# A text encoder in four queues: another order of a step, one transposition for two heads' maxima, closing norms inside the last layer

## Chip, cores, metric

The kernel runs on one core of a Trainium2 chip. The metric is the time of one execution on the device, in microseconds. Beside the median of some runs there is one profiled execution; all rows below are from it.

## The reference, cut to the text layers

The whole kernel computes three convolutions on 64 images, a text encoder on 64 token sequences of 77, an attention over both and a layer of experts. The change is in the text encoder alone: four layers, width 64, eight heads of eight, a hidden layer of 256. Note that k and v come from the same weights.

```python
x = emb[tokens] + positional_encoding(Sq, D)[None]
for i in range(L):                                        # L = 4
    q = (x @ Wq[i] + bq[i]) ...                           # 8 heads of 8
    k = (x @ Wv[i] + bv[i]) ...
    v = (x @ Wv[i] + bv[i]) ...
    attn = softmax(einsum("bhqd,bhkd->bhqk", q, k) / sqrt(8))
    y = (attn @ v) @ Wo[i] + bo[i]
    x = x + layer_norm(y, ln1_g[i], ln1_b[i])
    h = gelu(x @ W1[i] + b1[i])
    y = h @ W2[i] + b2[i]
    x = x + layer_norm(y, ln2_g[i], ln2_b[i])
return layer_norm(x, fin_g, fin_b)
```

## The kernel before, in words

The convolutions run first, then the text layers (`text_branch`), then attention and experts; each stage begins when the one before has ended on all engines.

**Tiling.** The 64 sequences go in 16 quads of four samples. A quad's rows are held as 77 partitions by 4 x 64 elements of `h_txt`. One quad in one layer is a unit of work q, so there are N = 64 units; units of the same quad are U = 16 apart.

**Stages of a unit.** x is cut into two parts for exact products (`hi_x`, `cut_x`), transposed (`turn_x`), copied out of PSUM (`set_xT`) and projected to k, q and v. k and q exist in two halves t = 0, 1 (four groups of 32 rows each, one head of half t in each group): `project_k(q, t)`, `lo_k`, `cut_k`, `split_k`; `project_q`, `lo_q`, `cut_q`; `project_v`, `set_v`. Then per sample b: `score`; `find_max` (the negative maximum of each head, written into `mpad`); `turn_max` (transposition of `mpad` into `maxT`); `join_max` (the transposed maxima are added to q as one more row, which meets a row of ones in k); `score_t` (scores again, transposed and with the maximum taken off); `exp`; `weigh`. Per pair of samples: `copy_outs`, `turn_outs`, `normalise_o`. Per quad: `turn_o`, `set_oT`, `project_o`, the first norm (`square_a`, `sum_squares_a`, `power_a`, `scale_a`, `shift_a`, `sum_a`), `cut_f`, `turn_f`, `set_fT`, `up(q, 1)`, `up(q, 0)`, two Gelus (`gelu`), `down`, the second norm (`square_y` to `sum_y`).

**Order.** Every engine has a list written out by hand, `step(n)`, of what it does in step n for units n, n-1, n-2 and so on: TensorE 30 entries, VectorE 21, ScalarE 18, GpSimd 8. Engines run their lists strictly in order and meet by semaphores. Two banks of PSUM (`work[0]`, `work[1]`) serve all projections and transpositions of quads in turn; a use waits until the use before it in that bank has been read (`take`). For example `project_v` uses the bank that `up(n-5, 1)` used before, and so waits for its Gelu.

**The end.** The closing norm of a quad is `fin(q)` on three engines (VectorE: statistics; GpSimd: power; ScalarE: four Identity activations; VectorE: `fin_gains`; GpSimd: `fin_add`). fin(0) is run near the end of the loop over steps, the other 15 behind it, mixed with what the last two units have left.

## Time and profile before

| | |
|---|---|
| median of 3 runs | 2341.99 us (2332.95 to 2347.82) |
| profiled execution | 2335.49 us, span 2333.3 us |
| TensorE busy (PE) | 2118.2 us, 91% |
| VectorE (DVE) | 1652.9 us, 71% |
| ScalarE (ACT) | 1356.3 us, 58% |
| GpSimd (POOL) | 991.5 us, 42% |
| granted clock of TensorE, mean | 0.921 |

Busy shares are means over stages that have different limits; the text layers are two fifths of the span. A granted clock of 1.00 is 2.4 GHz, of 0.50 it is 1.2 GHz; values between are means over a stretch. In rows of the timeline, "xN" is the number of instructions that one row merges, and what stands in brackets is the idle time before it and what ended it.

### The profile page before, as it was taken

To read this page: it belongs to the slowest core of one execution; us is meant where nothing else is said; L and a number is where in the kernel's file an instruction comes from. 1 tells how busy PE (TensorE), PEld (TensorE's weight loads), DVE (VectorE), ACT (ScalarE), POOL (GpSimd) and SP (SyncE) were. 2 spreads that over 40 slices of the span, in tenths; PEclk is the share of its full clock that TensorE was granted. 3 is DMA by queue.
4 is the path that set the end of the run, shared out by engine and by line. 5 is a ranking of instruction groups with operands and counts; after the bars stand their busy time and mean duration, and the time that the engine had idled before them with its cause. 6 is when DMAs were issued, how large, how long until landed. Compare 5 with 4: busy or idle time off the path is not lost. (4 is left out here: it accounts for less than half of the span.)

```text
span 2333.3 us, 58591 instructions
## 1 busy us (share of the span) xinstructions
PE 2118.2 (91%) x20593; PEld 1661.5 (71%) x20593; DVE 1652.9 (71%) x4963; ACT 1356.3 (58%) x2778; POOL 991.5 (42%) x1522
## 2 busy tenths in 40 slices
PE   6999999955999999999999998199999996999998
PEld 5999999954777777777777776166666664665665
DVE  4655555435587777777777786668888875888888
ACT  2222222211588778787888886466666665666663
POOL 4333333211355555555555554733333324443342
PEclk8999999975599999999999997589999996999999
DMA  3000003000000000000000000000000000000000
GB/s 92 15 14 13 13 13 81 12 1 0 2 3 2 2 2 3 2 2 2 3 2 3 2 3 2 0 2 2 2 2 2 2 2 3 10 9 9 9 9 11
DMA packets 38893, 21.13 MB, mean 9 GB/s; under 512 B 28697, under 2 KB 38041, under 8 KB 38555
## 3 DMA queue, kind: packets, MB, share of 16 engines
q1 hardware_dynamic: 38654, 17.97, 3.1%
q8 instruction: 147, 2.41, 0.4%
q14 instruction: 92, 0.75, 0.1%
HBM read 14.60 MB, written 3.36 MB: 8 GB/s over the span
## 5 line engine op out<-in xcount | busy, mean ns | idle before, releaser
L452 PE MATMUL im_c<-im_a_hi,im_w 128*128 128x256 f32 (+2 forms) x1920 | 427.8, 317 | 14.5 <-POOL im_a_lo L362 14.5
L452 PEld LDWEIGHTS im_c<-im_a_hi,im_w 128*128 128x128 f32 x1920 | 321.0, 190 | 31.6 <-POOL im_a_lo L362 14.7
L452 PE MATMUL im_c<-im_a_lo,im_w 128*128 128x256 f32 (+2 forms) x960 | 303.1, 316 | 0.0
L932 DVE TENSOR_REDUCE tx_mpad<-tx_scores 77x8 fp32r<-77x616 f32 x256 | 202.1, 789 | 18.6 <-PE tx_maxT L1407 18.3
L1241 ACT ACTIVATE tx_PT<-tx_scores_t 77x624 f32<-77x624 f32 x256 | 174.2, 681 | 29.6 <-PE tx_scores_t L1421 28.6
L356 POOL TENSOR_TENSOR im_rstd<-im_var_eps,im_power 128x4 f32<-128x4 f32 x64 | 68.6, 1072 | 283.2 <-DVE im_var_eps L291 283.2
L452 PEld LDWEIGHTS im_c<-im_a_lo,im_w 128*128 128x128 f32 x960 | 182.6, 190 | 8.4
L285 DVE BATCH_NORM_STATS2 im_stats<-im_h 128x6 f32<-128x128 f32 (+1 forms) x192 | 47.6, 302 | 190.7 <-ACT im_h L397 111.1
L2398 PE MATMUL ex_y<-ex_wd,ex_H_hi 128*128 128x512 f32 (+1 forms) x512 | 172.6, 418 | 0.0
L1106 POOL TENSOR_TENSOR tx_KB<-tx_KF,tx_half_rows 128x624 fp32r<-128x624 f32 x128 | 157.1, 1227 | 34.5 <-PE tx_scores_t L1421 24.7
L1787 DVE TENSOR_REDUCE at_mpad<-at_scores 128x4 fp32r<-128x820 f32 (+1 forms) x128 | 129.4, 1011 | 43.3 <-PE at_scores L2007 43.2
L391 ACT ACTIVATE im_a_hi<-im_normed 128x192 fp32r<-128x192 f32 (+1 forms) x192 | 63.0, 348 | 138.3 <-DVE im_normed L309 136.5
L2287 DVE TENSOR_REDUCE ex_summed<-ex_weighted 128x64 f32<-128x512 f32 (+1 forms) x128 | 135.4, 1058 | 4.4
L1873 POOL TENSOR_TENSOR at_xs<-at_z,at_xs 128x128 fp32r<-128x128 f32 x64 | 29.2, 456 | 246.0 <-ACT at_xs L1890 246.0
L1922 ACT ACTIVATE at_PT<-at_scores_t 128x824 f32<-128x824 f32 (+1 forms) x128 | 109.6, 856 | 30.9 <-PE at_scores_t L2030 27.0
L1437 PE MATMUL tx_out_bank<-tx_PT,tx_V 128*25 128x78 f32 x4096 | 124.9, 241 | 1.4 <-ACT tx_PT L1241 0.8
L1421 PEld LDWEIGHTS tx_scores_t<-tx_QP,tx_KB 64*77 64x77 f32 x2048 | 95.3, 149 | 42.3 <-issue 24.7
L1421 PE MATMUL tx_scores_t<-tx_QP,tx_KB 64*77 64x78 f32 x2048 | 124.2, 247 | 0.0
L1597 POOL TENSOR_TENSOR ex_rstd<-ex_var_eps,ex_power 128x2 f32<-128x2 f32 x64 | 44.5, 696 | 183.0 <-DVE ex_var_eps L1562 183.0
L1130 POOL TENSOR_TENSOR tx_a_rstd<-tx_a_sums,tx_power 77x4 f32<-77x4 f32 x64 | 64.9, 1014 | 132.5 <-DVE tx_a_sums L970 132.5
L362 POOL TENSOR_TENSOR im_a_lo<-im_normed,im_a_hi 128x192 fp32r<-128x192 f32 (+1 forms) x192 | 93.5, 516 | 52.4 <-ACT im_a_hi L391 52.4
L1232 ACT ACTIVATE tx_qk_lo<-tx_work,tx_cols_all,tx_lo_rows 128x312 fp32r<-128x312 f32 x128 | 78.1, 610 | 60.3 <-PE tx_work L1370 57.6
(314 smaller groups left out, 5829.2 us busy)
## 6 DMA issues: line engine op xcount, KB each, us to landing
im_x<-x SPq DMA_DIRECT2D x16, 384.0 KB, 3.4
out<-h SPq DMA_DIRECT2D x32, 64.0 KB
tx_toks<-x_txt SPq DMA_DIRECT2D x1, 1925.0 KB
im_raw<-L_tok_conv_w SPq DMA_DIRECT2D x1, 1280.0 KB, 8.6
out<-h SPq DMA_DIRECT2D x32, 38.5 KB
im_raw<-L_tok_conv_w SPq DMA_DIRECT2D x1, 960.0 KB, 4.6
im_raw<-L_tok_conv_w SPq DMA_DIRECT2D x1, 640.0 KB, 5.8
tx_raw_W<-L_txt_W SPq DMA_DIRECT2D x2, 256.0 KB, 6.5
```

Source lines behind the costliest of these rows:

```text
L362: last = pool.tensor_tensor(a_lo[c][:, par, b, :, 2:2 + J], normed[:, b, 0:cols * J].rearrange("p (d j) -> p d j", d=cols), a_hi[c][:, par ...
L452: last = pe.matmul(acc[:, :, d0:d1], w[c][:, slot, part], img[:, b0_:b1_, d0 + shift:d1 + shift, kj:kj + J], start=opens, stop=closes)
L932: dve.tensor_reduce(mpad[0:R].rearrange("p t (g m r) -> p g t m r", g=PAIRS, r=GROUP)[:, :, :, :, 3 * DH], scores[0:R, :, 0:WIDE].rearrang ...
L1106: pool.tensor_tensor(KB[:, q % 2, t], KF[:, t].bitcast(F32).unsqueeze(1).broadcast_to([P, 2, QW]), half_rows[:].unsqueeze(2).broadcast_to( ...
L1232: act.activation(qk_lo[:, t], bank(f"q{t}")[:, 0:QW], ACT.Identity, bias=col(q, 2 + t), scale=lo_rows[:, 0:1]).then_inc(q_lo_[t], 1)
L1241: act.activation(PT[0:R, b % 2], scores_t[0:R, :, 0:WIDE], ACT.Exp, scale=SCALE)\
L1421: last = pe.matmul(scores_t[0:R, g, at:at + SP_TXT], k, QP[rows, b % 2, t], start=True, stop=True)
L1437: last = pe.matmul(outT[GROUP * j:GROUP * j + V_COLS, b % 2], v, PT[:, b % 2, j // 2, at:at + SP_TXT], start=t == 0, stop=t == TENSORS - 1)
L1787: dve.tensor_reduce(mpad[0:n, tile].rearrange("p t (j r) -> p j t r", r=A_GROUP)[:, :, :, 3 * A_DH], scores[0:n, :, 0:WIDE].rearrange("p j ...
L1922: act.activation(PT[0:n, tile], scores_t[0:n, :, 0:WIDE], ACT.Exp, scale=SCALE).then_inc(exped, 1)
L2287: dve.tensor_reduce(summed[0:n, tile], weighted[0:n, tile].rearrange("p e d -> p d e"), AX.X, ALU.add)\
L2398: last = pe.matmul(acc, h[:, slot, half, at:at + n], wd[:, part, half, 0:WIDE], start=False, stop=half == HALVES - 1 and h is H_lo)
```

## The change

- **Order.** All four lists `step(n)` are written anew. Much of it lies one unit later now: TensorE takes `turn_x`, `project_k` and `project_q` of unit n-1 in step n (before, `turn_x`, both `project_k` and `project_q(n, 1)` were of unit n), the second norm is of unit n-6 on VectorE, ScalarE and GpSimd (before n-5). On ScalarE the Gelus are no longer neighbours: `copy_outs(n-3, 1)` stands between them. TensorE's list ends with `project_v`, `turn_outs`, `down`.
- **Maxima.** `mpad` has one plane of 128 columns, not two. The maximum of half 0 goes to row 24 of each group of 32, that of half 1 to row 25, and k has its row of ones at 24 in half 0 and at 25 in half 1. So one transposition per sample turns both, and `join_max` reads the one result twice. The set-up makes one more step function for it.
- **Closing norms.** `fin` of quad q follows `step` as soon as its last unit is done: on VectorE from step 54 on, one each step, on GpSimd and ScalarE a step later, with `fin_gains` and `fin_add` two norms behind; `fin_yn` has three buffers, not two. There is no list of left-overs behind the loops any more; the loops are longer (73 steps, 70 on TensorE).

The diff, with the lists cut to the new side where the old one is in the kernel above:

```diff
-        mpad = sb("mpad", [R, TENSORS, P], F32R)
+        mpad = sb("mpad", [R, P], F32R)
...
-                    for k, edge in enumerate((DH, 2 * DH, 3 * DH, 3 * DH + 1)):
+                    for k, edge in enumerate((DH, 2 * DH, 3 * DH, 3 * DH + 1, 3 * DH + 2)):
...
-                    dve.tensor_tensor(steps[:, 4:5], steps[:, 2:3], steps[:, 3:4], ALU.subtract).then_inc(masks, 1)
-                    dve.wait_ge(masks, 11)
+                    dve.tensor_tensor(steps[:, 5:7], steps[:, 2:4], steps[:, 3:5], ALU.subtract).then_inc(masks, 1)
+                    dve.wait_ge(masks, 12)
...
-                                      steps[:, 4:5].unsqueeze(1).broadcast_to([P, LAYERS, 2]), ALU.add)\
+                                      steps[:, 5:7].unsqueeze(1).broadcast_to([P, LAYERS, TENSORS]), ALU.add)\
...
-        fin_yn, fin_var_eps, fin_rstd = sb("fin_yn", [R, 2, QUAD, D]), sb("fin_var_eps", [R, 2, QUAD]), sb("fin_rstd", [R, 2, QUAD])
+        fin_yn, fin_var_eps, fin_rstd = sb("fin_yn", [R, 3, QUAD, D]), sb("fin_var_eps", [R, 2, QUAD]), sb("fin_rstd", [R, 2, QUAD])
...
-        maxT = p.psum(ctx, "tx_maxT", [P, TENSORS, SP_TXT])
+        maxT = p.psum(ctx, "tx_maxT", [P, SP_TXT])
...
@@ find_max
-                        dve.tensor_reduce(mpad[0:R].rearrange("p t (g m r) -> p g t m r", g=PAIRS, r=GROUP)[:, :, :, :, 3 * DH],
+                        dve.tensor_reduce(mpad[0:R].rearrange("p (g m r) -> p g r m", g=PAIRS, r=GROUP)[:, :, 3 * DH:3 * DH + TENSORS],
...
@@ join_max
-                        dve.tensor_tensor(QP[:, b % 2, :, 0:R], maxT[:, :, 0:R], QF[:, q % 2, :, b, 0:R].bitcast(F32),
-                                          ALU.add).then_inc(q_set, 1)
+                        dve.tensor_tensor(QP[:, b % 2, :, 0:R], maxT[:, 0:R].unsqueeze(1).broadcast_to([P, TENSORS, R]),
+                                          QF[:, q % 2, :, b, 0:R].bitcast(F32), ALU.add).then_inc(q_set, 1)
...
@@ VectorE
                 def step(n):
+                    normalise_o(n - 4, 1)
+                    scale_y(n - 6)
+                    join_max(n - 3, 3)
+                    find_max(n - 2, 0)
+                    sum_squares_y(n - 6)
+                    cut_k(n - 1, 1)
+                    scale_a(n - 4)
+                    find_max(n - 2, 1)
+                    join_max(n - 2, 0)
+                    cut_q(n - 1, 1)
+                    cut_k(n - 1, 0)
+                    sum_squares_a(n - 4)
                     find_max(n - 2, 2)
+                    normalise_o(n - 3, 0)
                     join_max(n - 2, 1)
+                    cut_q(n - 1, 0)
+                    sum_y(n - 6)
+                    find_max(n - 2, 3)
                     set_v(n - 1)
                     join_max(n - 2, 2)
                     sum_a(n - 4)
...
-                for n in range(N + 2):
+                for n in range(N + 9):
                     step(n)
+                    last = n - (N - U) - 6
+                    if 0 <= last < U:
+                        fin(last)
+                    if 2 <= last < U + 2:
+                        fin_gains(last - 2)
...
@@ GpSimd
                 def step(n):
                     cut_f(n - 5)
+                    shift_y(n - 6)
+                    shift_a(n - 4)
+                    power_y(n - 6)
                     split_k(n - 1, 1)
+                    split_k(n - 1, 0)
                     cut_x(n)
                     power_a(n - 4)
...
+                for n in range(N + 9):
                     step(n)
+                    last = n - (N - U) - 7
+                    if 0 <= last < U:
+                        fin(last)
+                    if 2 <= last < U + 2:
+                        fin_add(last - 2)
...
@@ ScalarE
                 def step(n):
+                    square_y(n - 6)
+                    set_xT(n - 1)
+                    exp(n - 3, 1)
+                    set_oT(n - 4)
+                    lo_k(n - 1, 1)
+                    hi_x(n)
+                    square_a(n - 4)
+                    exp(n - 3, 2)
+                    lo_q(n - 1, 1)
+                    lo_k(n - 1, 0)
                     copy_outs(n - 3, 0)
                     exp(n - 3, 3)
                     set_fT(n - 5)
                     lo_q(n - 1, 0)
                     gelu(n - 5, 1)
+                    copy_outs(n - 3, 1)
                     gelu(n - 5, 0)
                     exp(n - 2, 0)
...
+                for n in range(N + 9):
                     step(n)
+                    last = n - (N - U) - 7
+                    if 0 <= last < U:
+                        fin(last)
...
@@ TensorE: turn_max
-                        for t in range(TENSORS):
-                            last = pe.transpose(maxT[:, t, 0:R], mpad[0:R, t].bitcast(F32), ident[0:R, 0:R])
-                        last.then_inc(max_turned, 1)
+                        pe.transpose(maxT[:, 0:R], mpad[0:R].bitcast(F32), ident[0:R, 0:R]).then_inc(max_turned, 1)
...
                 def step(n):
+                    turn_x(n - 1)
+                    turn_max(n - 3, 3)
+                    score_t(n - 3, 1)
+                    score(n - 2, 0)
+                    project_k(n - 1, 1)
+                    turn_o(n - 4)
+                    weigh(n - 3, 0)
+                    turn_max(n - 2, 0)
+                    project_o(n - 4)
+                    score_t(n - 3, 2)
+                    score(n - 2, 1)
+                    project_q(n - 1, 1)
+                    project_k(n - 1, 0)
+                    weigh(n - 3, 1)
+                    score_t(n - 3, 3)
+                    score(n - 2, 2)
                     turn_f(n - 5)
+                    turn_max(n - 2, 1)
                     project_q(n - 1, 0)
+                    turn_outs(n - 3, 0)
                     up(n - 5, 1)
                     score_t(n - 2, 0)
+                    score(n - 2, 3)
+                    weigh(n - 3, 2)
+                    weigh(n - 3, 3)
                     up(n - 5, 0)
+                    turn_max(n - 2, 2)
                     project_v(n - 1)
                     turn_outs(n - 3, 1)
                     down(n - 5)
...
-                for n in range(N + 3):
+                for n in range(N + 6):
                     step(n)
```

## Rows read from the trace of the kernel before

**Rows 1.** Windows: stretch, length, busy us of each engine, granted clock (PEclk).

```profile
632.14:1410.85 778.71, 749.88 (x10500) 594.27 (x10500) 608.03 (x1681) 632.40 (x1160) 439.62 (x522) 0.96 0.01 2
1410.85:1501.03 90.18, 47.08 (x538) 37.56 (x536) 56.88 (x276) 52.35 (x120) 54.30 (x79) 0.63 0.01 1
1343.74:1382.46 38.72, 37.18 (x544) 29.23 (x544) 31.38 (x87) 32.63 (x61) 22.75 (x27) 1.00 0.01 2
720.02:734.40 14.38, 13.94 (x181) 11.21 (x182) 10.55 (x29) 10.94 (x21) 7.58 (x9) 0.88 0.01 3
642.54:720.02 77.48, 74.40 (x1087) 58.48 (x1087) 62.77 (x174) 65.28 (x121) 45.50 (x54) 1.00 0.01 2
```

**Rows 2.** Timeline of PE (start, us): transpositions of quads 5 and 63.

```profile
632.14 0.51 PE L1337 MATMUL tx_work<-ident,tx_xs 77*128 77x77 f32 x4
...
1410.85 0.44 PE L1337 MATMUL tx_work<-ident,tx_xs 77*128 77x77 f32 x4
```

**Rows 3.** Waits in the steady part: us in total, times, longest.

```profile
PEld tx_work L1380 <- issue: 28.4, 58, 0.5
...
PEld tx_scores L1396 <- DVE tx_mpad L932: 17.0, 59, 0.4
```

**Rows 4.** Timeline of one step, PE weight loads.

```profile
1357.59 0.20 PEld L1407 LDWEIGHTS tx_maxT<-ident,tx_mpad 77*128 77x128 f32 x2
1357.71 0.22 PEld L1445 LDWEIGHTS tx_out_bank<-ident,tx_oU 128*77 128x77 f32 x2
...
1360.50 0.30 PEld L1361 LDWEIGHTS tx_work<-tx_xT,tx_w_all 128*128 128x128 f32 x2
1360.76 0.39 PEld L1345 LDWEIGHTS tx_work<-ident,tx_o_rows 77*64 77x64 f32 x4
...
1363.91 0.30 PEld L1361 LDWEIGHTS tx_work<-tx_xT,tx_w_all 128*128 128x128 f32 x2
1364.40 0.35 PEld L1421 LDWEIGHTS tx_scores_t<-tx_QP,tx_KB 64*77 64x77 f32 x8 [0.19 <-issue]
...
1366.36 0.30 PEld L1370 LDWEIGHTS tx_work<-tx_xT,tx_w_all 128*128 128x128 f32 x2
```

**Rows 5.** Timeline of the same step, ACT.

```profile
1356.80 0.30 ACT L1247 ACTIVATE tx_oU<-tx_out_bank 128x156 f32<-128x156 f32 x1
...
1358.41 0.69 ACT L1241 ACTIVATE tx_PT<-tx_scores_t 77x624 f32<-77x624 f32 x1
...
1366.96 0.61 ACT L1232 ACTIVATE tx_qk_lo<-tx_work,tx_cols_all,tx_lo_rows 128x312 fp32r<-128x312 f32 x1 [0.80 <-PE tx_work L1370]
1367.59 1.28 ACT L1268 ACT_TABLE_LOAD   x1
1368.89 0.93 ACT L1268 ACTIVATE tx_HT<-tx_work,tx_cols_all 128x312 f32<-128x312 f32 x2
```

**Rows 6.** Timeline near the end: sums on DVE, with and without POOL beside them.

```profile
1456.52 0.72 POOL L1123 TENSOR_TENSOR tx_y_shifted<-h,tx_rows_all 77x256 f32<-77x256 f32 x1
1456.58 1.33 DVE L978 SCALAR_TENSOR_TENSOR h<-tx_a_scaled,tx_a_rstd,tx_a_shifted 77x64 f32<-77x64 f32 x4 [1.12 <-POOL tx_a_rstd L1130]
...
1474.71 0.87 DVE L1003 SCALAR_TENSOR_TENSOR h<-tx_y_scaled,tx_y_rstd,tx_y_shifted 77x64 f32<-77x64 f32 x4 [1.15 <-POOL tx_y_rstd L1137]
```

**Rows 7.** Timeline: the last closing norm on DVE, POOL and ACT.

```profile
1495.67 0.59 DVE L1018 BATCH_NORM_STATS2 tx_stats<-h 77x6 f32<-77x64 f32 x4
...
1497.02 1.01 POOL L1148 TENSOR_TENSOR tx_fin_rstd<-tx_fin_var_eps,tx_power 77x4 f32<-77x4 f32 x1 [0.18 <-DVE tx_fin_var_eps L1030]
1497.67 0.42 DVE L1010 TENSOR_TENSOR tx_fin_yn<-tx_fin_yn,tx_fin_g 77x256 f32<-77x256 f32 x1 [0.72 <-ACT tx_fin_yn L1276]
...
1498.34 1.43 ACT L1276 ACTIVATE tx_fin_yn<-h,tx_neg_mean_rstd,tx_fin_rstd 77x64 f32<-77x64 f32 x4 [0.71 <-POOL tx_neg_mean_rstd L1150]
...
1500.31 0.72 POOL L1141 TENSOR_TENSOR h<-tx_fin_yn,tx_fin_b 77x256 f32<-77x256 f32 x1 [1.33 <-DVE tx_fin_yn L1010]
```

**Rows 8.** The page's slices (58.3 us each): granted clock in tenths.

```profile
PEclk8999999975599999999999997589999996999999
```

More of the change, by code:

```diff
@@ L1490, in step @@
+                    weigh(n - 3, 2)
+                    weigh(n - 3, 3)
                     up(n - 5, 0)
-                    weigh(n - 3, 3)
+                    turn_max(n - 2, 2)
                     project_v(n - 1)
-                    score(n - 2, 3)
-                    turn_max(n - 2, 2)
                     turn_outs(n - 3, 1)
                     down(n - 5)
-                    turn_x(n)
-                    weigh(n - 2, 0)
-                    score_t(n - 2, 1)
-                    turn_max(n - 2, 3)
@@ L1501, in step @@
-                    project_k(n, 1)
-                    turn_o(n - 3)
-                    score_t(n - 2, 2)
-                    weigh(n - 2, 1)
-                    project_o(n - 3)
-                    project_q(n, 1)
-                    score(n - 1, 0)
-                    turn_outs(n - 2, 0)
-                    project_k(n, 0)
-                    score_t(n - 2, 3)
                 pe.wait_ge(outs_cleared, 6)
-                for n in range(N + 3):
+                for n in range(N + 6):
```

111 lines of the change are left out of this document (7 added, 104 removed).

## The prediction

> **What bounds the kernel now.** I read the windows view first, to find the stage, then TensorE's timeline inside it, then the waits, and last the timelines of the three other engines for one step. The stage in question is the text layers. From the transposition of quad 5 (632.14 us) to that of quad 63 (1410.85 us) lie 58 steps in 778.71 us; from there to the end of the text stage there are 90.18 us more [rows 1, 2]. In the steady part TensorE is busy 749.88 of 778.71 us, ScalarE 632.40, VectorE 608.03, GpSimd 439.62 [rows 1]. TensorE leads, but all but GpSimd are above three quarters, so an order that makes TensorE denser soon meets ScalarE.
>
> Three steps at the full clock take 38.72 us, 12.91 each; a step with a fall of the clock takes 14.38 at a granted 0.88 [rows 1]. 58 steps at 12.91 are 748.6, so the falls cost 30.1 us in all, some 20 of them at 1.47. They come while TensorE is busy 13.94 of 14.38 us, so no long pause of the engine stands behind them [rows 1].
>
> In the steady part TensorE waits for two things worth counting: the weights of project_v sit 28.4 us in 58 steps (0.49 each), which ends when the Gelu has freed the bank, and those of score 17.0 us in 59 (0.29) for the maxima of the sample before [rows 3]. The rest of a step is issue. There, what follows what has a price: after a projection of 312 columns a full-height operation follows 0.26 us later (project_k to turn_o, 1360.50 to 1360.76), but an operation on 64 rows follows 0.49 later (project_k to score_t, 1363.91 to 1364.40, with 0.19 of idle time) [rows 4].
>
> **The step, part by part (rows of one step at the full clock).** Start: 12.91 us.
> Waits removed: project_v stands later behind the Gelu and each find_max has more between it and its score: -0.78 (0.49 + 0.29) [rows 3].
> Order of TensorE: four projections are followed by a 64-row or 32-column operation now (project_q 1, project_k 0, up 1, up 0), two in the new order (project_k 0 by weigh, up 1 by score_t): 2 x 0.23 = -0.46. The transposition of sample 3 now stands before score_t, which I price the same: +0.23 [rows 4].
> Transpositions: four fewer per step. Two take 0.12 us from start to start of what follows, and their weight loads 0.20 [rows 4]; one is therefore worth 0.06 to 0.10. I take 0.075, near the start spacing, as TensorE's starts set the step: -0.30. On VectorE find_max writes the same eight columns and join_max the same 154, so I put both at no change; a broadcast read of PSUM is in no row, and 0.1 us either way on each of four would lie in VectorE's 2.4 us of idle time (12.91 less 31.38 / 3) [rows 1].
> New waits: I laid TensorE's new order out with these spacings (turn_x at 0, project_k 1 at 1.5, project_o 2.8, project_k 0 4.5, turn_f 6.1, project_q 0 6.6, up 0 9.3, project_v 9.7, down 10.6) and put each producer in its own engine's order against it. Nearly all are ready in time, but with margins of 0.1 to 0.3 us. Four seem to arrive about 0.1 late: project_o after set_oT, project_k 0 after scale_a, turn_f after cut_q 1, project_q 0 after cut_k 0. Each holds all that is queued behind it on TensorE: +0.4, an estimate (0 if none is late, 1.0 if each is late by 0.25).
> Sum: 12.91 - 0.78 - 0.46 + 0.23 - 0.30 + 0.40 = **12.0 us**. Bounds: 11.6 without new waits, 12.6 with the late ones.
>
> One chain has no slack left. From project_q 0 to the score_t of the next step that waits for exp(n-2, 0), ScalarE runs lo_q, the load of the Gelu's table, two Gelus with a copy between, the load of Exp's table, and exp. By rows: 1366.36 to 1369.82 for the first part (3.46), then 0.30 + 1.28 + 0.69: 5.7 us [rows 4, 5]. In the new order TensorE has about 5.6 us of pieces between the same two points. So the two agree, and whatever is added to this chain lengthens the step one for one.
>
> The row of the load shows 1.28 us, and the Gelu starts 1.30 after the load's start [rows 5]. The Trainium skill, "ScalarE: Activation LUTs", section "What ACT_TABLE_LOAD costs", counts 1.28 for the load and 1.38 more for a drain, 2.66 for each switch. By that rule ScalarE would need 10.88 + 2.76 = 13.6 us in a step that took 12.91, so the trace does not agree; if the new order did expose the drain, the step would be near 14.7, which is the slow rival's price below.
>
> VectorE has a second price. The four sum operations of one quad take 0.87 us by themselves (1474.71), and 1.33 where GpSimd's shift_y runs beside them (1456.58 and 1456.52) [rows 6]. In the new order sum_y starts about where GpSimd has cut_x and power_a. The extra 0.46 falls mostly into the wait of find_max(n-2, 3) behind it, and I count 0.1 of it in the 0.4 above. The Trainium skill, "SBUF — State Buffer", section "SBUF: two separate sides", calls the port pair of these two engines an exclusive lock that the loser waits for; the row agrees (+0.46 beside an instruction of 0.72).
>
> **The four terms, against the profiled execution (2335.5 us, span 2333.3; the median of the runs is 2342.0, 0.3% above).**
> a) Steps from quad 5 up to the first closing norm, 48: 48 x (12.0 - 12.9) = **-43** (bounds -62 and -14).
> b) Steps with closing norms that still have a full load, 10. One norm costs VectorE 1.35 us for statistics (1495.67 to 1497.02, where GpSimd goes on with them) and 0.42 for gains, ScalarE 1.43, GpSimd 1.01 and 0.72 for power and add [rows 7]. GpSimd hides its share (22.75 / 3 = 7.6 of 12.9 us busy), and the moved fin waits there stand behind power_a, the last piece of its step. On ScalarE the norm, with its wait for GpSimd's scale, stands right after exp, ahead of square_y and set_xT; behind set_xT wait project_k and with it all projections. On VectorE it stands ahead of normalise_o and scale_y, behind which turn_o waits, and find_max. ScalarE and VectorE pay side by side, so I count once, 1.2 of the 1.43: 13.2. Floor: ScalarE's 10.88 + 1.43 = 12.3, and VectorE's 10.46 + 1.77 = 12.2 [rows 1, 7]; ceiling 14.2, with both engines late and two collisions of 0.46. 10 x (13.2 - 12.9) = **+3** (-6 and +13).
> c) The end. Now: 90.2 us from turn_x(63) [rows 1]. x_new of quad 63 is there at 1475.58, 64.7 after it [rows 6]; the other 25.5 us, up to 1501.03, are norms. In the new order only the last norm is left then: from its statistics to the end of GpSimd's last add, 1495.67 to 1501.03, 5.4 us [rows 7]. Six norms stand on VectorE within the 64.7 (by the code), and the granted clock of the whole end is 0.63 [rows 1]; I take 58 (52 to 66, as the norms still share these steps). 58 + 5.4 = 63: **-27** (-33 and -18).
> d) The falls of the clock, now 30.1 us. Rows don't say why one step has a fall and the next none: the six steps from 642.54 on ran at 1.00 throughout, one of three such stretches in the 58 steps, and the order was the same [rows 1]. With another order and length of a step they can go or come. I take a third of them to stay: **-20** (-30 if none stays, +10 if there are a third more).
> The start I leave as it is (4 us either way): slices 10 and 11 of the page, 525 to 642 us, are at half the clock [rows 8], and up to turn_x(5) the same operations run in the same depth of pipeline. One more VectorE instruction in the set-up is 0.2 us.
> Sum: -43 + 3 - 27 - 20 = -87; 2335.5 - 87 = **2248 us**.
>
> **Rivals.**
> 1. The chain through both table loads is longer than the rows say, by 0.6: the step is 12.6, a closing step 13.8, no fall is saved: -14 + 9 - 24 = -29, 2306 us. For it: 5.7 against 5.6, and a semaphore hop at each piece. Against: the hops are already in the row's starts.
> 2. Slower: the copy between the two Gelus, or a square after them, costs one more pair of loads, or the loads last twice as long; the place is the same chain, the price 2.6 us, the step 14.6. 48 x 1.7 + 10 x 3.0 - 20 = +92: 2427. It decides from 13.6 us a step (1.6 on the chain), where 58 x 0.65 less 27 and the clock's nothing is over 1%. Against it: copies, squares and Identity run under both tables now, with two loads in a step [rows 5].
> 3. The clock: a fall in every step, at 1.47. 48 x 0.6 + 10 x 1.8 - 27 - 30 = -10: 2325, no change that can be told. For it: over long stretches every second step has a fall now, and no row excludes the other. Against it: the three stretches without one.
> 4. The norms don't leave the end: if each of the last steps waits for its norm in turn, c) is -8 and the time 2267, inside my range.
>
> **How the numbers follow.** Forecast 0.60, rival 1 0.22, rivals 2, 3 and 4 0.06 each. The bounds of the forecast's terms together run from 2200 to 2330 (with the start); they hardly all fall on one side. 2205 to 2318 leaves out rivals 2 and 3, part of rival 1's upper side, and little else. About 1% (23 us) is what a measurement here tells from none, so the line is at 2318: faster 0.60 + 0.06 + three quarters of 0.22 = 0.82; within 0.11; slower 0.07.
>
> **What the changed profile would show.** project_v twice 12.0 us apart at the full clock (right: 11.6 to 12.6); TensorE's idle time before project_v and before score gone; one transposition of tx_mpad per sample, 256; two table loads a step; steps of 13 us and more from the first bn_stats on, with set_xT waiting behind four Identity activations; under 70 us from turn_x(63) to the last add; fewer stretches at 0.88. I am wrong if ScalarE or VectorE shows no idle time at 12.6 or more, or if set_xT is what TensorE waits for in every step.

## The result, and the profile after

The changed kernel takes 2231.98 us (median of four runs, 2217.75 to 2242.49) against 2338.98 for the kernel before: a ratio of 0.9536, interval 0.9473 to 0.9598. The profiled execution took 2217.75 us, 117.7 less than the one shown before; it is the fastest of the four, 14 us below their median. Every ratio here is one of means of runs in the chip's fast state, so it can differ a little from the quotient of the medians beside it, and one slow run of the fifth experiment (2404.71 us) is not in its ratio. The forecast was 2248. The total fits, but the terms do not: the steps gained 72 us where 43 were forecast, the norms inside the steps cost more than they save where a gain was forecast, and the start, put at nothing, came to 17 us.

The windows view of the changed kernel (columns as in [rows 1]): quads 5 to 54, quads 54 to 63, the end of the text stage; then one full step at the full clock, and two of the steps with a closing norm.

```profile
615.18:1176.34 561.16, 546.70 (x8677) 446.45 (x8675) 518.85 (x1422) 530.65 (x981) 369.12 (x441) 1.00 0.01 3
1176.34:1310.24 133.90, 122.92 (x1597) 102.25 (x1595) 112.98 (x359) 110.38 (x213) 84.31 (x106) 0.80 0.01 2
1310.24:1382.41 72.17, 54.53 (x529) 44.95 (x527) 44.98 (x177) 42.17 (x89) 40.63 (x56) 0.54 0.01 2
1154.86:1166.30 11.44, 11.16 (x178) 9.10 (x178) 10.48 (x29) 10.72 (x21) 7.40 (x9) 1.00 0.01 1
1206.42:1218.38 11.96, 11.42 (x180) 9.23 (x179) 11.33 (x31) 10.83 (x21) 8.26 (x11) 0.98 0.01 3
1218.38:1237.05 18.67, 16.46 (x180) 14.04 (x179) 14.30 (x51) 14.05 (x29) 10.95 (x15) 0.65 0.00 1
```

In the kernel before the same two long stretches are these; together they are the first row of [rows 1].

```profile
632.14:1293.19 661.05, 636.80 (x8872) 505.17 (x8871) 513.84 (x1420) 534.40 (x980) 371.41 (x441) 0.95 0.01 2
1293.19:1410.85 117.66, 113.08 (x1632) 89.10 (x1631) 94.19 (x262) 98.00 (x180) 68.21 (x82) 0.99 0.01 2
```

Line by line, before to after: quad 5 starts 17.0 us earlier (632.14 to 615.18); 49 steps fall from 661.05 to 561.16, -99.9; the nine closing steps rise from 117.66 to 133.90, +16.2; the end falls from 90.18 to 72.17, -18.0; all that follows the text is 1.2 us longer. The 49 steps split further. A step at the full clock was 12.91 [rows 1] and is 11.44, and 49 x 1.47 is 72. The other 28 are the falls of the clock: the stretch before had 0.95 of the clock, the one after has 1.00 (28 is 19 falls at the 1.47 of a fall before, by [rows 1]). In the page's slices the dip stands in the closing steps now, with 98777 where [rows 8] has 97589:

```profile
PEclk8999999985699999999998775799999978999999
```

**Where 1.47 us of a step went.** Reading TensorE by busy time misleads, since pipelined operations overlap (score_t lasts 0.47, and what follows it starts 0.30 later). I took the time from each operation's start to the start of the next instead; these add up to the step. Means of 5 steps before (from 642.54 us) and of 34 after (from 700 to 1100 us), in us per step:

```
                                      before  after
score_t (4)                            1.69   1.19
weigh (4)                              2.08   1.47
turn_f                                 0.62   0.32
turn_x, turn_o, turn_outs              1.29   1.06
turn_max (8 transpositions, then 4)    0.94   1.17
score (4)                              1.22   1.17
project_v                              0.64   0.55
project_k, project_q, up               2.49   2.55
project_o, down                        1.95   1.96
sum                                   12.92  11.44
```

The wait ahead of project_v is counted in weigh before and in turn_max after, as these stand ahead of it. The rows behind some of these lines, first of the kernel before (timeline of TensorE: start, us):

```profile
667.57 0.47 PE L1437 MATMUL tx_out_bank<-tx_PT,tx_V 128*25 128x78 f32 x16
668.37 0.71 PE L1380 MATMUL tx_work<-tx_w_all,tx_xT 128*77 128x64 f32 x8 [0.33 <-ACT tx_HT L1268]
...
671.70 0.47 PE L1421 MATMUL tx_scores_t<-tx_QP,tx_KB 64*77 64x78 f32 x8
672.10 0.35 PE L1407 MATMUL tx_maxT<-ident,tx_mpad 77*128 77x77 f32 x2
...
677.58 0.38 PE L1396 MATMUL tx_scores<-tx_KB,tx_QF 64*77 64x156 f32 x4 [0.16 <-DVE tx_mpad L932]
```

and of the changed one:

```profile
954.46 0.47 PE L1380 MATMUL tx_scores_t<-tx_QP,tx_KB 64*77 64x78 f32 x8
954.76 0.35 PE L1357 MATMUL tx_scores<-tx_KB,tx_QF 64*77 64x156 f32 x4
955.04 0.74 PE L1396 MATMUL tx_out_bank<-tx_PT,tx_V 128*25 128x78 f32 x32
955.71 0.55 PE L1420 MATMUL tx_work<-tx_xTf,tx_w_all 128*128 128x312 f32 x2
956.10 0.23 PE L1367 MATMUL tx_maxT<-ident,tx_mpad 77*128 77x77 f32 x1
956.55 0.71 PE L1341 MATMUL tx_work<-tx_w_all,tx_xT 128*77 128x64 f32 x8 [0.22 <-ACT tx_HT L1242]
```

score_t lasts 0.47 in both, but what follows it starts 0.40 later before (671.70 to 672.10) and 0.30 later now (954.46 to 954.76): in the new order each score_t is followed by score, both on 64 rows. The kernel before has one such pair too, and there it took 0.48 (665.96 to 666.44), because score stood waiting for its maxima: find_max on VectorE ended at 666.38 (665.59 + 0.79). So 0.30 is the price without a wait. Two weighings side by side take 0.67 (955.04 to 955.71), single ones 0.40 and more each. score's wait for the maxima (0.16 at 677.58, and 17.0 us of its weights in [rows 3]) is gone, and so is the one of that pair. The wait for the Gelu ahead of project_v is not gone; it is smaller. The waits view of the changed kernel, 620 to 1176 us:

```profile
PE tx_work L1341 <- ACT tx_HT L1242: 10.0, 48, 0.2
...
PEld tx_work L1341 <- issue: 19.6, 48, 0.4
```

The row of the weights answers to the first of [rows 3]: 0.49 a step there, 0.41 now.

The view lists no idle time under 0.15 us, so short waits have to be looked for in the timeline. The weights of project_v are loaded 0.11 after its Gelu ends. The weights of project_k 0 are loaded 0.12 after scale_a ends on VectorE (first two rows), those of the first score_t of a step 0.11 after the exponential ends on ScalarE (last row; the exponential is the last row of the next fence):

```profile
950.91 0.42 DVE L963 TENSOR_TENSOR tx_a_scaled<-tx_work,tx_rows_all 77x256 f32<-77x256 f32 x1 [0.26 <-ACT tx_a_square L1228]
...
951.45 0.30 PEld L1322 LDWEIGHTS tx_work<-tx_xT,tx_w_all 128*128 128x128 f32 x2 [0.18 <-issue]
...
959.12 0.38 PEld L1380 LDWEIGHTS tx_scores_t<-tx_QP,tx_KB 64*77 64x77 f32 x8 [0.20 <-issue]
```

It is the same in every step from 700 to 1100 us: 0.11 to 0.12 for project_k 0, score_t and project_v, and also for project_o behind set_oT and project_q 0 behind cut_k 0. So TensorE starts five operations of a step as soon as another engine lets it.

ScalarE between project_q 0 and the next score_t, which answers to [rows 5]:

```profile
953.96 0.61 ACT L1206 ACTIVATE tx_qk_lo<-tx_work,tx_cols_all,tx_lo_rows 128x312 fp32r<-128x312 f32 x1
954.59 1.28 ACT L1242 ACT_TABLE_LOAD   x1
955.89 0.52 ACT L1242 ACTIVATE tx_HT<-tx_work,tx_cols_all 128x312 f32<-128x312 f32 x1
956.30 0.29 ACT L1221 ACTIVATE tx_oU<-tx_out_bank 128x156 f32<-128x156 f32 x1
956.48 0.52 ACT L1242 ACTIVATE tx_HT<-tx_work,tx_cols_all 128x312 f32<-128x312 f32 x1
957.02 1.28 ACT L1215 ACT_TABLE_LOAD   x1
958.32 0.69 ACT L1215 ACTIVATE tx_PT<-tx_scores_t 77x624 f32<-77x624 f32 x1
```

It runs without a gap. project_v starts at 956.55, 0.14 after the **first** Gelu ends (955.89 + 0.52): the first Gelu is its gate, not the second.

**The closing steps.** Where norms begin, TensorE stops twice, and the rows say for whom (timeline, TensorE, ScalarE and VectorE):

```profile
1178.86 0.43 PE L1306 MATMUL tx_work<-ident,tx_o_rows 77*64 77x77 f32 x4 [0.81 <-DVE tx_y_scaled L988]
...
1185.61 1.27 DVE L1003 SCALAR_TENSOR_TENSOR h<-tx_y_scaled,tx_y_rstd,tx_y_shifted 77x64 f32<-77x64 f32 x4
...
1189.07 1.42 ACT L1250 ACTIVATE tx_fin_yn<-h,tx_neg_mean_rstd,tx_fin_rstd 77x64 f32<-77x64 f32 x4
...
1191.21 0.52 PE L1322 MATMUL tx_work<-tx_xT,tx_w_all 128*128 128x312 f32 x2 [1.25 <-ACT tx_xT L1177]
```

turn_o waits 0.81 behind the statistics on VectorE, project_k waits 1.25 behind the four Identities on ScalarE. At the full clock such a step is 11.96 or 12.39, less than the 13.2 forecast. But every second one is like the last row of the first fence, 18.67 at 0.65 of the clock: TensorE falls to half (0.50, that is 1.2 GHz, from 1193.2 to 1206.9 for example), and the whole stretch is at 0.80. Such a fall costs 6.7 us (18.67 against 11.96); one of the kernel before cost 1.47.

The last closing norm, which answers to [rows 7]:

```profile
1376.93 0.60 DVE L1018 BATCH_NORM_STATS2 tx_stats<-h 77x6 f32<-77x64 f32 x4
...
1379.72 1.43 ACT L1250 ACTIVATE tx_fin_yn<-h,tx_neg_mean_rstd,tx_fin_rstd 77x64 f32<-77x64 f32 x4 [1.01 <-POOL tx_neg_mean_rstd L1136]
...
1381.69 0.72 POOL L1127 TENSOR_TENSOR h<-tx_fin_yn,tx_fin_b 77x256 f32<-77x256 f32 x1 [0.65 <-DVE tx_fin_yn L1010]
```

From its statistics to the end of the last add are 5.5 us, as forecast (5.4). The 66.7 ahead of it were forecast at 58; the same stretch took 64.7 before, so taking the norms out did not shorten it.

### The profile page after: what moved, and what is told of

Its sections match the earlier page's. It is cut to its first block and busy times, and to the rows that moved or that the text cites. A ratio compares the mean times of both kernels' runs of the same rounds, so it can differ in the third digit from the quotient of the medians.

```text
span 2215.9 us, 58079 instructions
## 1 busy us (share of the span) xinstructions
PE 2029.6 (92%) x20337; PEld 1610.9 (73%) x20337; DVE 1664.7 (75%) x4964; ACT 1353.6 (61%) x2778; POOL 989.8 (45%) x1522
## 5 line engine op out<-in xcount | busy, mean ns | idle before, releaser
L452 PE MATMUL im_c<-im_a_hi,im_w 128*128 128x256 f32 (+2 forms) x1920 | 428.3, 317 | 14.4 <-POOL im_a_lo L362 14.4
L1396 PE MATMUL tx_out_bank<-tx_PT,tx_V 128*25 128x78 f32 x4096 | 115.2, 245 | 0.4 <-DVE tx_o_rows L954 0.4
L2349 PEld LDWEIGHTS ex_y<-ex_wd,ex_H_hi 128*128 128x128 f32 (+1 forms) x512 | 76.4, 169 | 48.5 <-issue 31.8
L2234 DVE TENSOR_TENSOR ex_weighted<-ex_y,ex_gate 128x512 f32<-128x512 f32 (+1 forms) x128 | 87.9, 687 | 21.7 <-PE ex_y L2349 17.4
```

The costliest lines, as they stand in the source:

```text
L452: last = pe.matmul(acc[:, :, d0:d1], w[c][:, slot, part], img[:, b0_:b1_, d0 + shift:d1 + shift, kj:kj + J], start=opens, stop=closes)
L1396: last = pe.matmul(outT[GROUP * j:GROUP * j + V_COLS, b % 2], v, PT[:, b % 2, j // 2, at:at + SP_TXT], start=t == 0, stop=t == TENSORS - 1)
L2234: dve.tensor_tensor(weighted[0:n, tile], y[2 * par + tile][0:n], gate[0:n, 2 * b + tile].unsqueeze(2).broadcast_to([n, EXPERTS, D]), ALU.m ...
L2349: last = pe.matmul(acc, h[:, slot, half, at:at + n], wd[:, part, half, 0:WIDE], start=False, stop=half == HALVES - 1 and h is H_lo)
```

## The experiments

Four kernels take the change apart, the next four ask what sets the step and what lets the clock fall, the last four undo single places of the new order or of the maxima. From the fifth on, the base is the kernel of the fourth, which ran on another chip than they did; ratios are against the kernel before, which ran beside each. Step lengths are those at the full clock in the profile.

### One transposition in the old order

```diff
 # the kernel before, with the changed kernel's turn_max, masks and join_max
-                        for t in range(TENSORS):
-                            last = pe.transpose(maxT[:, t, 0:R], mpad[0:R, t].bitcast(F32), ident[0:R, 0:R])
+                        pe.transpose(maxT[:, 0:R], mpad[0:R].bitcast(F32), ident[0:R, 0:R])
```

> The kernel before with the maxima alone changed: one transposition per sample, old order, norms at the end as before. Theory A (the order does it, one transposition is worth some 0.08 us): the full step goes from 12.91 to about 12.6, the falls of the clock stay, 2315 to 2330 us. Theory B (the transposition does it, as it stands in the loop from find_max over join_max to score_t): the step comes near 12.0 and the time under 2290.

Measured: 2320.88 us (10 runs) against 2331.99, ratio 0.9968 (0.9933 to 1.0003): no difference that can be told. The step goes from 12.91 to 12.84, so four transpositions are worth 0.07, not the 0.30 of the prediction. The expectation that the falls stay did not hold in the profile: six falls in the 49 steps where the kernel before had 19 (0.97 of the clock against 0.95, 644.2 us against 661.0). That is one profile of each.

### The new order with two transpositions

```diff
 # the changed kernel, with the old turn_max, masks and join_max
-                        pe.transpose(maxT[:, 0:R], mpad[0:R].bitcast(F32), ident[0:R, 0:R])
+                        for t in range(TENSORS):
+                            last = pe.transpose(maxT[:, t, 0:R], mpad[0:R, t].bitcast(F32), ident[0:R, 0:R])
```

> The changed kernel with the maxima as before: two transpositions per sample in the new order, norms spread. Theory A: step 11.44 + 0.3 = 11.75 at the full clock, 2235 to 2255 us. Theory B: step near 12.5, 2285 or more. If the one transposition is what holds the clock up, falls come back in the 48 steps ahead of the norms; if the order does, they don't.

Measured: 2250.72 us, ratio 0.9669 (0.9573 to 0.9764). The step is 11.44 here as well, where A had 11.75, and the 49 steps run at 1.00: the order alone makes the step and keeps the clock, and the transposition adds nothing to either. The 28 us by which its profile is longer lie elsewhere, 11 in the start and 19 in the closing steps (152.8 us instead of 133.9, each of them with a fall of the clock). The last experiment asks whether the start belongs to the transposition. For the closing steps that stays open; the runs of the two kernels overlap (2239.51 to 2255.54 here, 2217.75 to 2242.49 there).

### The norms behind the loop

```diff
                     step(n)
-                    last = n - (N - U) - 6
-                    if 0 <= last < U:
-                        fin(last)
+                for last in range(U):      # likewise on GpSimd and ScalarE
+                    fin(last)
```

> The changed kernel with all 16 closing norms behind the loop. Theory A (spreading the norms gains nothing, because four stretches at half the clock in steps 55 to 63 cost what the shorter end gives): steps 54 to 63 at 11.44 and a granted 1.00, 19 us less than the changed kernel there, the end some 20 to 30 us longer, in all 2220 to 2245. Theory C (the spreading is worth the 27 us of the forecast): 2255 to 2265.

Measured: 2197.94 us (2196.67 to 2199.26), ratio 0.9443 (0.9362 to 0.9524). No run of it is as slow as the fastest of the changed kernel. The nine steps and the end:

```profile
1174.20:1277.10 102.90, 100.25 (x1597) 81.86 (x1596) 95.34 (x263) 97.47 (x181) 67.79 (x81) 1.00 0.01 3
1277.10:1363.70 86.60, 41.04 (x529) 33.36 (x527) 55.45 (x274) 53.32 (x121) 55.57 (x80) 0.66 0.01 1
```

Spreading the norms shortens the end by 14.4 us (86.6 to 72.2) and lengthens the nine steps by 31.0 (102.9 to 133.9): a loss, and a larger one than A expected.

### Three norms in each draining step

```diff
-                    last = n - (N - U) - 6
-                    if 0 <= last < U:
-                        fin(last)
+                    for q in norms(n):     # the quads with N + q // 3 == n; a buffer for each
+                        fin(q)
```

> The changed kernel with no norm before step 64, then three in each of steps 64 to 68 and one in 69, a buffer for each quad. Theory A: the ten full steps keep 11.44 us and the full clock (19 us less), and the emptying steps, whose VectorE is busy 45 of 72 us now, take most of the norms beside their other work: 2205 to 2222 us. Rival: VectorE and ScalarE become the bound of the emptying steps (16 norms at 1.8 and 1.4 us): the end grows by 20 us and nothing is gained.

Measured: 2193.48 us (2192.07 to 2194.11), ratio 0.9426 (0.9346 to 0.9506), the fastest of all kernels here and below both expectations. The nine steps are undisturbed (102.92 at 1.00), the end is 83.92:

```profile
612.94:1173.42 560.48, 546.11 (x8677) 446.02 (x8675) 518.65 (x1422) 530.64 (x981) 369.08 (x441) 1.00 0.01 3
1173.42:1276.34 102.92, 100.27 (x1596) 81.88 (x1595) 95.33 (x263) 97.42 (x181) 67.78 (x81) 1.00 0.01 3
1276.34:1360.26 83.92, 47.81 (x529) 38.79 (x527) 58.75 (x274) 51.95 (x121) 55.95 (x80) 0.62 0.00 1
```

### A second copy between the two Gelus

```diff
                         act.wait_ge(weighed, q * QUAD + 2 * pair + 2)
+                        if pair:
+                            act.activation(oU_twin[:], outT, ACT.Copy)
                         act.activation(oU[:], outT, ACT.Copy).then_inc(out_copied, 1)
```

> The base is the kernel with the closing norms in the draining steps (2193.5 us, full step 11.43). Between the two Gelus of each step ScalarE copies the weighted sums a second time, into a tile that nobody reads; one such copy takes 0.29 us there and nobody waits for it but ScalarE's own next instruction. Theory (ScalarE sets the step: it is busy 10.83 of 11.44 and the chain lo_q, table load, Gelu, copy, Gelu, table load, exponential has no slack): the full step grows by 0.25 to 0.30, to about 11.7, and the 63 steps take some 16 to 19 us more, if the clock keeps its level. Rival (TensorE sets the step, ScalarE has slack): the step grows by 0.05 or less, the time by under 4 us.

Measured: 2216.92 us, ratio 0.9505 (0.9448 to 0.9563). The step is 11.62, +0.19 for a copy of 0.29: this chain has about 0.10 to spare, neither nothing nor enough. TensorE has a new wait, for the exponential behind the second table load, 0.25 in each step:

```profile
PE tx_scores_t L1374 <- ACT tx_PT L1210: 11.1, 44, 0.3
```

The total grew by 23 us, of which 63 x 0.19 = 12 are steps; by the profile another 12.8 came behind the text stage, where the clock rose later (see the last experiment).

### A cast moved from ScalarE to GpSimd

```diff
-                        act.activation(xs[0:R, :, 0:D], quads(q), ACT.Copy).then_inc(x_hi, 1)
+                        pool.tensor_copy(xs[0:R, :, 0:D], quads(q)).then_inc(x_hi, 1)
```

> The same base; the cast of the rows for turn_x (0.41 us on ScalarE in each step) is moved to GpSimd, just ahead of the subtraction that follows it there. Theory (ScalarE sets the step): the step falls by what TensorE's other waits allow, from 11.43 to between 11.0 and 11.25, and the time by 12 to 27 us. Rival (TensorE sets it): the step stays within 0.05 of 11.43 and the time within 4 us. A third way: GpSimd's cast comes late (it is behind the two splits of the keys), turn_x waits for it at the head of the step and the step grows by up to 0.5.

Measured: 2214.76 us, ratio 0.9513 (0.9471 to 0.9555). The step stays at 11.43. ScalarE has 14.7 us less to do in 49 steps (515.92 against 530.64) and turns them into a new wait of its own, for project_o:

```profile
ACT tx_a_square L1220 <- PE tx_work L1400: 18.8, 45, 0.4
```

So ScalarE's total load doesn't set the step; what is added to its chain through the table loads lengthens it (the experiment before). The time is longer than the base's by one fall of the clock in the start and by 16 us behind the text stage.

### VectorE's part of the norms alone in the closing steps

```diff
-                    for q in norms(n):
-                        fin(q)
+                    last = n - (N - U) - 6   # VectorE only; all else stays in the drain
+                    if 0 <= last < U:
+                        fin(last)
```

> The same base; VectorE's part of the closing norms alone (the statistics, ten small instructions for a quad) goes back to one in each of steps 54 to 69, as in the changed kernel; the rest stays in the draining steps. In the changed kernel these steps took 133.9 us, in the base 102.9. If VectorE's share delays the rows that TensorE waits for and this is what lets the clock fall: the nine steps from the 54th take 112 us at full clock (12.4 each, as the changed kernel's first one) and 125 to 134 if the clock falls with them. If ScalarE's four Identities and the wait of TensorE at project_k behind them are the cause: 103 to 112 and no fall before the 60th step.

Measured: 2222.88 us, ratio 0.9584 (0.9507 to 0.9662); the nine steps take 131.8 us; a step with the pause takes 12.4 where the clock stays full. The pause of TensorE ahead of turn_o, and two stretches, all nine steps and the first of them up to the fall:

```profile
1176.97 0.43 PE L1298 MATMUL tx_work<-ident,tx_o_rows 77*64 77x77 f32 x4 [0.80 <-DVE tx_y_scaled L992]
```

```profile
1174.44:1306.24 131.80, 124.36 (x1597) 103.62 (x1595) 106.52 (x362) 100.79 (x181) 69.09 (x83) 0.77 0.01 2
1174.44:1177.80 3.36, 2.47 (x42) 1.72 (x40) 3.26 (x18) 2.09 (x6) 2.49 (x4) 1.00 0.03 7
```

### ScalarE's part alone

```diff
                     step(n)
+                    last = n - (N - U) - 7
+                    if 0 <= last < 10:
+                        act.wait_ge(x_new, N - U + last + 1)
+                        for b in range(QUAD):
+                            act.activation(fin_junk[:, b], quads(last)[:, b], ACT.Identity,
+                                           bias=lo_rows[0:R, 1:2], scale=lo_rows[0:R, 0:1])
```

> The same base; in the same steps ScalarE alone has more to do: four Identities of one head's rows each into a tile that nobody reads, at the end of the step, where the changed kernel has the closing norm's four. Nothing of VectorE or GpSimd is added there. If ScalarE's 1.42 us and the pause of TensorE at project_k are the cause of the fallen clock: the nine steps take 125 to 134 us with falls of the clock in every second step. If VectorE's statistics are the cause: 103 to 112 us (a step of 11.5 to 12.4) with the clock full.

Measured: 2242.39 us, ratio 0.9624 (0.9578 to 0.9671); the nine steps take 136.5 us. (Each Identity reads the 64 columns of one sample, as the closing norm's do.) The pause is ahead of project_k here:

```profile
1206.33 0.53 PE L1320 MATMUL tx_work<-tx_xT,tx_w_all 128*128 128x312 f32 x2 [1.25 <-ACT tx_xT L1172]
```

```profile
1192.42:1328.95 136.53, 127.33 (x1597) 107.16 (x1595) 94.40 (x262) 110.62 (x213) 68.10 (x81) 0.74 0.01 2
1203.83:1207.20 3.37, 2.03 (x34) 1.63 (x36) 1.98 (x8) 2.97 (x9) 2.49 (x4) 1.00 0.00 0
```

Each part **by itself** lets the clock fall, so neither is the cause alone; both expectations named one and excluded the other. The chip is not the cause: on the same one the fifth and the sixth experiment, without norms in these steps, kept 1.00 of the clock (104.7 and 103.0 us). The clock fell 0.8 to 0.9 us after the end of a pause, of 0.80 in one and of 1.25 in the other. In the changed kernel the pause of 0.81 in the first closing step brought no fall, the pause of 1.25 in the second did. A pause of this size can bring a fall; it need not.

### project_k 0 behind the weighing

```diff
-                    project_k(n - 1, 0)
                     weigh(n - 3, 1)
+                    project_k(n - 1, 0)
                     score_t(n - 3, 3)
```

> The base is the kernel with the closing norms in the draining steps (2193.5 us, full step 11.43). On TensorE alone two neighbours change places: the weighing of sample 1 goes ahead of project_k 0, so that project_k 0 is followed by operations on 64 rows (score_t). The prediction prices such a transition at 0.23 us. Theory (the step is the sum of TensorE's pieces, and transitions are a part of it): the full step grows by 0.15 to 0.25, the time by 10 to 16 us. Rival (the step is set by a loop through several engines, in which TensorE's pieces have room): within 0.05 us a step and 4 us.

Measured: 2228.36 us, ratio 0.9535 (0.9492 to 0.9577), step 11.82. More than either side expected, and not for the reason priced: the three neighbours together take 1.37 us from start to start in this order and 1.36 in the base's, so a projection followed by 64 rows costs nothing here. What grew is a wait of project_q 0, for the bank that cut_k 0 reads; project_k 0 is 0.38 later, and all that hangs on it:

```profile
PE tx_work L1322 <- DVE tx_KF L905: 13.2, 43, 0.3
```

This place, "project_q 0 after cut_k 0", is one of the four where the prediction expected a new wait. In the new order it is just in time: a shift of 0.38 costs 0.39. In the profile, which is 44 us longer than the base's, 22 us lie in the steps, 12 in the start and 9 behind the text stage.

### The two weighings apart

```diff
-                    score(n - 2, 3)
                     weigh(n - 3, 2)
+                    score(n - 2, 3)
                     weigh(n - 3, 3)
```

> The same base. In the new order the weighing of samples 2 and 3 stand together on TensorE; by the groups of six steps at full clock all weighings cost 10.1 us there and 11.3 in the kernel before, 0.20 a step, which the prediction has no term for. Here score of sample 3 goes between the two again, and nothing else changes. Theory (the neighbourhood saves it): the full step grows by 0.15 to 0.30, the time by 10 to 19 us. Rival (the loop has room for it): within 0.05 us and 4 us. The other end: score now waits less, or its maxima come later and hold turn_max of sample 3 at the head of the next step, up to 0.3 more.

Measured: 2218.03 us, ratio 0.9485 (0.9445 to 0.9526), step 11.64, +0.21. The stretch from this score_t to up 0 costs 1.65 us instead of 1.26: two weighings apart cost 0.80 instead of 0.67, and the weighing of sample 2, now right behind score_t, starts 0.55 after it, where score started 0.29 after it, because it waits for normalise_o (its weights are loaded 0.11 after that ends, in every step). So this kernel does not try the pair of weighings by itself. project_v's wait for the first Gelu is used up by that, but the second Gelu now waits for up 0 and starts 0.82 after the first (949.33 to 950.15), where in the changed kernel it is 0.59 (955.89 to 956.48); the load, the exponential and score_t follow it, and score_t is where TensorE waits:

```profile
PE tx_scores_t L1371 <- ACT tx_PT L1209: 10.8, 43, 0.3
```

Of the 26 us by which the profile is longer than the base's, 12 lie in the steps and 13 in the start.

### The copy behind both Gelus

```diff
                     gelu(n - 5, 1)
-                    copy_outs(n - 3, 1)
                     gelu(n - 5, 0)
+                    copy_outs(n - 3, 1)
```

> The same base. On ScalarE the copy of the weighted sums goes behind the second Gelu instead of between the two, as in the kernel before. project_v then gets its bank 0.29 us earlier (it waits 0.21 in each step), turn_outs gets the copy 0.5 later. Theory (the chain from lo_q through both table loads with the second Gelu's end as the gate of project_v sets the step): the step falls by 0.05 to 0.2, the time by 3 to 12 us. Rival (the chain goes on through the copy, the load and the exponential, which end where they ended): the step stays within 0.05 or grows by up to 0.1, where turn_outs now waits in project_v's place.

Measured: 2205.59 us, ratio 0.945 (0.9394 to 0.9506), step 11.45. The rival was right: project_v waits as before (9.1 us, 44 times, in the base and here), because it is the first Gelu that frees its bank. Of the 10 us by which the profile is longer than the base's, 1.5 lie in the steps and 8.4 behind the text stage.

### Two transpositions, norms in the drain

```diff
 # the base with the old turn_max, masks and join_max
```

> The same base with two transpositions of the maxima per sample again, as in the kernel before, so without disturbance by closing norms. Theory (a transposition is worth nothing in the new order's step): the full step stays at 11.43 to 11.45 and the time within 5 us of 2193.5. Rival (it is worth something through the clock, as the later rise and the falls in the profile with two transpositions and spread norms suggest): step unchanged, but the rise comes 35 us later or falls appear among the steps, and the time is 10 to 30 us longer. By the prediction's term of 0.075 for each it would be 0.30 a step and 19 us.

Measured: 2211.74 us, ratio 0.9467 (0.9422 to 0.9511). The 49 steps take the same time as in the base to 0.1 us, though TensorE is busy 7.5 us more (553.61 against 546.11), and the clock is full; it also rises as early as in the base:

```profile
615.21:1175.60 560.39, 553.61 (x8873) 462.50 (x8871) 515.94 (x1422) 531.13 (x981) 369.61 (x441) 1.00 0.01 3
1363.11:1435.00 71.89, 55.69 (x314) 37.46 (x324) 35.89 (x116) 26.85 (x53) 21.17 (x54) 0.52 0.00 1
```

So the rise is no effect of the transposition, and no falls appear among the steps. By the profile 15.8 of the 18 us lie behind the text stage, in code that the two kernels share: up to 1435 us this kernel runs at 0.52 of the clock, the base at 0.79.

```profile
1360.26:1435.00 74.74, 59.65 (x510) 40.37 (x514) 50.86 (x155) 38.38 (x80) 27.37 (x69) 0.79 0.01 1
```

The chip does not decide it: in the 74.74 us behind the text stage the tenth experiment, on the same chip as this one, has 0.79 and this one 0.54; on the chip of the seventh and the sixth they have 0.78 and 0.54.

And the start shows the same play of the clock with no cause in the code at all. The kernels with VectorE's part alone and with ScalarE's part alone ran on one chip and have the same instructions there; between 592 and 640 us the first ran at full clock, the second at half:

```profile
592.00:640.00 48.00, 45.79 (x739) 37.08 (x739) 41.69 (x113) 41.85 (x80) 28.25 (x34) 1.00 0.01 3
```

```profile
592.00:640.00 48.00, 47.79 (x483) 39.65 (x477) 27.91 (x71) 27.64 (x51) 17.80 (x21) 0.50 0.01 2
```

## Why the prediction was right, and where it was not

**The total** is inside the range and 1% from the forecast, by errors that partly cancel, which is luck: 29 us too little gain in the steps, 8 in the falls and 17 in the start stand against 13 us too much hope for the closing steps, 9 for the end.

**Waits removed, -0.78: measured -0.37.** Score's wait for the maxima went as said (0.29). Project_v's did not: 0.49 became 0.41, since the step shrank until the Gelu was the gate again. This is the step of the prediction that failed in kind: it removed a wait at its old length, without asking what the wait would be at the new one. A third wait went that it had not seen, 0.19 of another score for its maxima (666.44); it is counted in the next term.

**Order, -0.23 net: measured about -1.1, by other pairs.** The 0.23 came from one pair of [rows 4] whose second weight load had 0.19 of idle time in it; by start to start the pair costs 0.45 against 0.37, and by the ninth experiment nothing. The pairs that pay were not in the prediction: score directly behind score_t (4 x 0.10, one of them 0.19 with the wait: -0.50), the weighings (-0.23: 2.08 less the 0.38 by which the one ahead of project_v is longer than the others, against 1.47; two of them together give 0.13 of it), the transpositions turn_x, turn_o and turn_outs in other company (-0.23), project_v and score (-0.14). None of these pairs was tried by itself: the tenth experiment parts the two weighings, but brings in a wait with it. So it is shown that the order makes the step; which pair gives how much is read from one profile of each. The Trainium skill, "TensorE: Matmul & The Clock Gate", section "Part 3: Packing small matmuls", states that a weight load overlaps running matmuls only if its row group differs from theirs. The spacing of 0.30 against 0.40 is in keeping with it, as score and score_t change between two halves of the rows. But by the rows a load starts inside matmuls that use the same rows as well (the weights of turn_max at 955.96, up 0 from 955.71 to 956.26, an end that is modelled), so the trace leaves the rule open, and no run here shows the mechanism by itself.

**Transpositions, -0.30: measured 0.07 in the old order, 0.00 in the new one.** Their time is busy time that TensorE would otherwise spend waiting (7.5 us more busy, 0.1 us less length). In the new order each of the four stands ahead of an operation that starts as soon as another engine lets it (score_t, project_o, project_q 0, project_v), and with one transposition or two that operation starts equally long after it, to 0.02.

**New waits, +0.40: three of the four places named are there.** project_o, project_k 0 and project_q 0 start as soon as set_oT, scale_a and cut_k 0 have ended; only turn_f is free (0.16 behind cut_q 1). project_k 0's wait is about 0.14 (its weights have 8.7 us of idle time in 48 steps): it starts 0.51 after project_q 1, where two such projections in a row took 0.37 before (project_q, up). The others stand behind a transposition, and no run tells how much of their spacing is wait. That places of this kind have nothing to spare the ninth experiment shows.

**The chain through the table loads** was named as the one without slack. That is confirmed in substance: 0.29 more on it cost 0.19, 0.41 less beside it gave nothing. score_t, the exit that was named, starts as soon as the exponential has ended. Another exit was missed: project_v waits for the first Gelu, and from project_q 0 over lo_q and the load to there ScalarE needs longer than TensorE, by those 0.22 us. The reading that the step now hangs on this ring, TensorE from project_v round to project_q 0, then lo_q, load and Gelu, is argued from these waits; no kernel was run that shortens it. The load takes 1.28 and the Gelu starts 1.30 after the load's start, in the new order too; the drain of 1.38 that the Trainium skill adds in "ScalarE: Activation LUTs", "What ACT_TABLE_LOAD costs", is in no row here, and neither is the further load of the second rival.

**Falls of the clock, -20: measured -28**, all of them in the 49 steps. That is inside the bounds, but a share was taken without a reason, so the fit is luck. The new order is enough for it, as it has no fall there with two transpositions either; why the old order had them stays open.

**Closing steps, +3 for ten: measured +16 for nine**, against the steps of before; against undisturbed new steps (102.9) the norms cost 31. The engines' pieces are smaller than forecast (0.81 and 1.25 of waiting add 0.5 to 0.95 to a step at the full clock, where 1.2 was forecast). What failed is the term's ceiling: it priced pauses and collisions, and left the clock out, though d) said that falls can come, and the third rival priced them at 1.47 each where they cost 6.7 here. Experiments seven and eight show that either engine's pause suffices.

**The end, -27: measured -18.** The last norm alone is 5.5 us, as said. The stretch ahead of it was 66.7 instead of 58; the whole end ran at a clock of 0.54 where the kernel before had 0.63.

**The start, 0: measured -17.** The same code gave the early and the late rise in two kernels on one chip, so this part is no effect of the change that can be claimed.

**Collisions.** sum_y takes 1.27 instead of 0.87 in the new order, gains 0.95 instead of 0.42 in the closing steps, beside GpSimd, as forecast for the first; in the step it is hidden.

## What to carry to other kernels

Price a reordering by the start-to-start spacing of each pair of neighbours, not by busy time, and a wait at the length that the new step will give it. Before work is spread over steps that are full on every engine, ask whether the pause it makes could cost the clock: here the kernel with the same norms in the draining steps is 26 us shorter in the profile (2192.07 against 2217.75), and 19 of them lie in the nine steps and the end. A stretch that hangs on when the clock rises needs several runs before it is laid to a change.

## What was not expected of the hardware

The granted clock of a stretch can differ by up to a factor of two between kernels whose code there is the same (0.50 and 1.00 from 592 to 640 us; 0.52 and 0.79 behind the text stage), for 12 us between quads 0 and 5 and 16 us behind the text. Which step has a fall and which has none, no row here says.
